# Graph layer: compares against digits held in PSUM, and an output stage that is one three-batch pipeline

## The diff under test

Three edits. In `place_edges` ScalarE copies the 16 low digits of a group, for both directions, to a PSUM tile `pD` as 32-bit values, and the low-digit comparison of VectorE reads them there. In the same loop the halves of Wa are loaded, added and stored as `wsum` in HBM, one half of one type per group for 38 groups. `store_sums` and `output` become one block: `W` is loaded from `wsum`, GpSimd gathers as soon as the sums are stored and runs five batches ahead of the scatters, and the loop step of VectorE holds the first normalisation of batch m, the start of the second of m-1 and the end of the second of m-2, with a square root for each.

```diff
 place_edges, ScalarE
+            def digits(g):
+                for d in range(2):
+                    if not (isinstance(g, int) and g == 0):
+                        act.wait_ge(s_ohl[d], g)
+                for d in range(2):
+                    last = nc.scalar.activation(pD[:, d, :], piece[d][:, 0, bass.ds(g * SG, SG)], ACT.Copy)
+                last.then_inc(s_dig, 1)
...
             def body(g, par, i, more):
+                if more:
+                    digits(g + 1)
                 act.wait_ge(s_scat[par], i * (16 * SG))
 place_edges, VectorE
             def low_digits(d, par, col):
-                nc.vector.tensor_tensor(oh_lo[:, par, d], bc(piece[d][:, 0, bass.ds(col, SG)], 1, P), k.ramp16[:], ALU.is_equal).then_inc(s_ohl[d], 1)
+                nc.vector.tensor_tensor(oh_lo[:, par, d], bc(pD[:, d, :], 1, P), k.ramp16[:], ALU.is_equal).then_inc(s_ohl[d], 1)
...
+            def half_sums(h, i):
+                dve.wait_ge(s_wl[h], 32 * (i + 1))
+                nc.vector.tensor_tensor(wa[h][:, 0, :], wa[h][:, 0, :], wa[h][:, 1, :], ALU.add).then_inc(s_wa[h], 1)
+            with dve.Fori(0, S.T) as i:
+                for par in range(2):
+                    body(2 * i + par, par, i, True)
+                    half_sums(par, i)
...
 store_sums and output, now one output(); the queue of SyncE
                 sp.dma_start(joint[0:(NO - 1) * P, 0:OUT].rearrange("(o p) f -> p o f", p=P),
                              t[:, 0:NO - 1, 0:OUT]).then_inc(s_o, 16)
             sp.dma_start(joint[(NO - 1) * P:N, 0:OUT], t[0:S.LAST, NO - 1, 0:OUT]).then_inc(s_o, 16)
-            sp.wait_ge(s_o, 32 if NO > 1 else 16)
-                nc.scalar.dma_start(W[:, c], Wa[:, c * P:(c + 1) * P, :].rearrange("t p n -> p t n")).then_inc(s_w, 16)
-                nc.scalar.dma_start(W2[:, c], Wa[:, OUT + c * P:OUT + (c + 1) * P, :].rearrange("t p n -> p t n")).then_inc(s_w, 16)
-            nc.vector.tensor_tensor(W, W, W2[:], ALU.add).then_inc(s_wr, 1)
+            sp.wait_ge(s_o, STORED)
+            for c in range(OC):
+                sp.dma_start(W[:, c], wsum[:, c * P:(c + 1) * P, :].rearrange("t p n -> p t n")).then_inc(s_w, 16)
             for j, of in enumerate((gamma, beta)):
                 sp.dma_start(par[:, :, j * IN:(j + 1) * IN], bc(of, 0, P)).then_inc(s_par, 16)
 GpSimd
             def gathers(n):
                 if n >= RB:
-                    pool.wait_ge(s_z, n - RB + 1)
+                    pool.wait_ge(s_m1, n - RB + 1)
...
-            for n in range(RB - 1):
+            pool.wait_ge(s_o, STORED)
+            for n in range(RB + 1):
                 gathers(n)
             for n in range(NBT):
-                if n + RB - 1 < NBT:
-                    gathers(n + RB - 1)
+                if n + RB + 1 < NBT:
+                    gathers(n + RB + 1)
                 pool.wait_ge(s_z, n + 1)
 ScalarE
                 if m:
-                    act.wait_ge(s_m2, m)
+                    act.wait_ge(s_m1, m)
                     for j in range(B):
...
+                    act.wait_ge(s_q1, m)
+                    nc.scalar.activation(root1[(m - 1) % 2][:], dev[:, 1, :], ACT.Sqrt, scale=1.0 / IN, bias=eps[:]).then_inc(s_r1, 1)
                 if m < NBT:
...
-                act.wait_ge(s_var, m + 1)
-                nc.scalar.activation(root[:], var[:], ACT.Sqrt).then_inc(s_root, 1)
+                    act.wait_ge(s_q0, m + 1)
+                    nc.scalar.activation(root0[:], dev[:, 0, :], ACT.Sqrt, scale=1.0 / IN, bias=eps[:]).then_inc(s_r0, 1)
 VectorE
-            for m in range(NBT + 1):
-                n = m - 1
+            for m in range(NBT + 2):
+                a, b = m - 1, m - 2
+                if 0 <= a < NBT:
+                    dve.wait_ge(s_r0, a + 1)
+                    last = nc.vector.reciprocal(inv[:, 0, :], root0[:])
+                if b >= 0:
+                    dve.wait_ge(s_r1, b + 1)
+                    last = nc.vector.reciprocal(inv[:, 1, :], root1[b % 2][:])
+                if 0 <= a < NBT:
+                    for j in range(B):
+                        last = nc.vector.scalar_tensor_tensor(out=v[a % 2][:, j, :], in0=u[:, j, :], scalar=inv[:, 0, j:j + 1], in1=x[:, j, :],
+                                                              op0=ALU.mult, op1=ALU.add, accum_out=total[:, 1, j:j + 1])
...
+                if b >= 0:
+                    if b >= 2:
+                        dve.wait_ge(s_sc[b % 2], 16 * B * (b // 2))
+                    for j in range(B):
+                        last = nc.vector.tensor_scalar(z[b % 2][:, j, :], v[b % 2][:, j, :], mean1[b % 2][:, j:j + 1], inv[:, 1, j:j + 1],
+                                                       ALU.add, ALU.mult)
+                    last.then_inc(s_z, 1)
```

More of the change, by code:

```diff
@@ L612, in place_edges @@
         bq = s.sb("bq", [1, 3 * S.TD])
+        wa = [s.sb(f"wa{h}", [P, 2, S.IN]) for h in range(S.OC)]
+        s_wl, s_wa, s_ws = [[s.sem(f"{n}{h}") for h in range(S.OC)] for n in ("wl", "wa", "ws")]
+        assert S.OC == 2 and S.T < NG // 2 - 1
         s_none, s_clear, s_wb, s_blk, s_edge, s_tab, s_ang, s_two = [
@@ L624, in _, with halves, half_sum @@
         def _(sp):
+            def halves(q):
+                t, h = divmod(q, S.OC)
+                if t:
+                    sp.wait_ge(s_ws[h], 16 * t)
+                for a in range(2):
+                    sp.dma_start(wa[h][:, a, :], Wa[t, a * S.OUT + h * P:a * S.OUT + (h + 1) * P, :]).then_inc(s_wl[h], 16)
+            def half_sum(q):
+                t, h = divmod(q, S.OC)
+                sp.wait_ge(s_wa[h], t + 1)
+                sp.dma_start(wsum[t, h * P:(h + 1) * P, :], wa[h][:, 0, :]).then_inc(s_ws[h], 16)
             def attributes(g):
@@ L653, in _ @@
                 attributes(g)
+                if 2 <= g - 2 < S.T * S.OC:
+                    halves(g - 2)
+                elif g == 2:
+                    halves(0)
+                    halves(1)
+                if 0 <= g - 3 < S.T * S.OC:
+                    half_sum(g - 3)
                 while part < PARTS and NG * part <= g * PARTS:
@@ L667, in _ @@
             sp.wait_ge(s_ang, 16 * 4 * S.G)
+            for h in range(S.OC):
+                sp.wait_ge(s_ws[h], 16 * S.T)
         @block.scalar
@@ L679, in counters @@
                 nc.scalar.activation(cur[:, d, 0, :], whole[:, d, :], ACT.Copy, scale=128.0, bias=-128.0 * MAGIC).then_inc(s_cur[d], 1)
+            def digits(g):
[5 more added lines that the diff above has]
+                last.then_inc(s_dig, 1)
+            digits(0)
             transposed(0, 0)
@@ L857, in body @@
                 assert n_link[0] == PER, n_link
-            in_turns(dve, NG, body)
+            def half_sums(h, i):
[5 more added lines that the diff above has]
+                    half_sums(par, i)
+            with dve.Fori(S.T, NG // 2 - 1) as i:
+                for par in range(2):
+                    body(2 * i + par, par, i, True)
+            body(NG - 2, 0, NG // 2 - 1, True)
+            body(NG - 1, 1, NG // 2 - 1, False)
             link, _ = chain(dve, s_end)
@@ L1591, in _, with output @@
                 nc.vector.tensor_tensor(sums[:, :, a:a + w], sums[:, :, a:a + w], old[:, :, b:b + w], ALU.add)
-def store_sums(nc, k, S, total, joint, W, Wa, ba, b3, ones3, free):
-    OUT, NO, N, OC = S.OUT, S.NO, S.N, S.OC
+def output(nc, k, S, sums, free, W, wsum, joint, ba, gamma, beta, out):
+    T, OUT, IN, B, NBT, N, OC, NO = S.T, S.OUT, S.IN, S.B, S.NBT, S.N, S.OC, S.NO
     AW = S.VW + S.H
-    t = total[:].rearrange("p (o f) -> p o f", f=AW)
+    RB = 4
+    t = sums[:].rearrange("p (o f) -> p o f", f=AW)
@@ L1600, in store_sums @@
     with ExitStack() as ctx:
[L1601 to L1605, removed]
-        less = s.sb("less", [3, 2])
-        s_o, s_w, s_wr, s_b, s_part = s.sem("o"), s.sem("w"), s.sem("wr"), s.sem("b"), s.sem("part")
+        s = Scope(nc, ctx, "out")
+        flat = sums[:, 0:T * 2 * IN]
+        par = flat.rearrange("p (t n) -> p t n", t=T)
@@ new lines, in output @@
+        b3 = s.sb("b3", [3, T * IN], BF16)
+        ones3 = s.sb("ones3", [3, P], BF16)
+        assert RB * B * (OUT + IN) <= S.NT * (S.H + 1)
+        rows = free[:].rearrange("p t f -> p (t f)")[:, 0:RB * B * (OUT + IN)].rearrange("p (n b f) -> p n b f", n=RB, b=B)
+        row = [rows[:, n] for n in range(RB)]
+        aT = [s.sb(f"aT{n}", [P, B, OUT]) for n in range(2)]
+        work = s.sb("work", [P, 6, B, IN])
+        y, u, v, z = work[:, 0], work[:, 1], [work[:, 2 + n] for n in range(2)], [work[:, 4 + n] for n in range(2)]
@@ new lines, in output @@
+        raw = work[0:3].rearrange("p n b f -> p (n b f)")[:, 0:T * IN]
+        parts = s.sb("parts", [P, T * IN], BF16)
+        part = parts[0:3, :]
+        sq = parts[:].bitcast(F32)[:, 0:2 * B * IN].rearrange("p (a j n) -> p a j n", a=2, j=B)
+        assert 6 * B >= T
+        less = s.sb("less", [3, 2])
+        eps = s.sb("eps", [P, 1])
+        total = s.sb("total", [P, 2, B])
```

(76 more changed lines are left out.)

32 lines of the change are left out of this document (23 added, 9 removed).

## The computation

```python
def _L0_gnn_ref(x, node_type, edge_index, edge_attr, Wk, bk, Wq, bq, Wv, bv, Wa, ba, gamma, beta, w_time, b_time):
    row, col = (edge_index[0], edge_index[1])            # 200000 edges, col sorted; 6250 nodes, 256 wide
    K = typed_linear(x, Wk, bk, node_type)               # one of 19 weight matrices per node, 192 wide
    Q = typed_linear(x, Wq, bq, node_type)
    V = typed_linear(x, Wv, bv, node_type)
    e0, e1, e2 = [time_emb(edge_attr[:, c], w_time, b_time) for c in range(3)]   # cos(log(t + 1) * w + b), 32 wide
    att, v = edge_msgs(K[row], Q[col], V[row], e1, e2)
    att_i, v_i = edge_msgs(K[col], Q[row], V[col], e2, e1)
    att = seg_softmax(att, col, n)
    att_i = seg_softmax(att_i, row, n)
    res = concat([(v * att[:, :, None]).reshape(-1, H * DK), e0], axis=1)
    res_i = concat([(v_i * att_i[:, :, None]).reshape(-1, H * DK), e0], axis=1)
    agg = segment_sum(res, col, n) + segment_sum(res_i, row, n)                  # 256 wide
    o = typed_linear(concat([agg, agg], axis=1), Wa, ba, node_type)              # Wa: 19 x 512 x 256
    y = o + x
    yn = (y - y.mean(-1)) / sqrt(y.var(-1) + LN_EPS)
    return yn * gamma[node_type] + beta[node_type]

x = _layernorm(x + _L0_gnn_ref(x, node_type_19, stack([src, dst]), edge_attr_5, ...), axis=-1)
```

## Baseline

| what | us |
|---|---|
| timed, median of 3 | 8318.28 |
| the profiled execution's own time | 8307.89 |
| its span | 8306.2 |
| GpSimd over 500 to 1700 us (57 groups placed): scatters busy / idle, all of it its own issue | 906.1 / 294.7 |
| the same stretch, VectorE busy of 1200.0 | 912.9 |
| the same stretch, ScalarE waiting for landed scatters | 204.8 + 152.3 |
| a scatter with no low-digit comparison beside it | 0.96 |
| low-digit comparison, 128x2048 bf16, two to a group | 1.216 |
| `store_sums`: first issue to the barrier's end | 7970.9 to 8030.6 |
| gamma and beta (`par`): issue to landing | 8031.0 to 8057.0 |
| loop of `output`, from there to the end | 8057 to 8306 |
| in 8058 to 8306: VectorE busy / GpSimd busy, of 248.0 | 149.2 / 128.2 |

### Its profile

The page is one execution under the profiler, slowest core; times in us unless marked ns, Lnnn a source line. Parts: engine busy times, 40 slices in busy tenths (PEclk is TensorE's granted clock), DMA queues, the critical chain, the costliest instruction groups (busy, mean ns, idle before and its releaser), DMA issues. The chain is left out here.

```text
span 8306.2 us, 132567 instructions
## 1 busy us (share of the span) xinstructions
PE 5525.8 (67%) x34300; PEld 3963.4 (48%) x34301; DVE 6021.8 (72%) x8969; ACT 4415.5 (53%) x12513; POOL 5863.6 (71%) x6077
## 2 busy tenths in 40 slices
PE   7766666666666766766767667724777772599944
PEld 6456666666663333333333333313555551488833
DVE  8377777777777888778878877854666662788865
ACT  0144444444445666666666666624666661488833
POOL 3667777777777777777777777756777773388835
PEclk5877777777778888888888888867999996799967
DMA  2553334333336898988889888977999999599952
GB/s 77 184 177 116 110 109 131 110 110 110 113 106 221 291 298 295 294 294 293 295 293 292 294 294 292 291 179 266 392 389 388 388 387 121 132 288 288 288 196 87
DMA packets 1538065, 1926.85 MB, mean 232 GB/s; under 512 B 428201, under 2 KB 1343379, under 8 KB 1537563
## 3 DMA queue, kind: packets, MB, share of 16 engines
q1 hardware_dynamic: 1038814, 1009.21, 39.7%
q0 software_dynamic: 255392, 674.52, 25.5%
q10 hardware_dynamic: 243616, 240.92, 8.5%
HBM read 1085.11 MB, written 867.87 MB: 235 GB/s over the span
## 5 line engine op out<-in xcount | busy, mean ns | idle before, releaser
L1141 PE MATMUL exch_pG<-far_tab,exch_ohT 128*128 x3328 | 1627.0, 642 | 634.5 <-ACT exch_kc L1056 631.7
L1002 POOL DMA_INDIRECT exch_row<-table,exch_of x1664 | 1597.5, 960 | 554.7 <-issue 524.9
L888 POOL DMA_INDIRECT recs<-place_rec,place_addr x1568 | 1572.6, 1003 | 538.6 <-issue 505.3
L1518 PE MATMUL sum_pS<-sum_row,sum_oh 128*128 128x260 f32 x6656 | 1628.4, 404 | 436.8 <-DVE edge_acc L1568 338.3
L1518 PEld LDWEIGHTS sum_pS<-sum_row,sum_oh 128*128 128x128 f32 x6656 | 1297.5, 200 | 767.4 <-DVE edge_acc L1568 413.6
L1141 PEld LDWEIGHTS exch_pG<-far_tab,exch_ohT 128*128 128x128 f32 x3328 | 745.0, 230 | 1465.6 <-issue 1421.7
L1216 POOL DMA_INDIRECT bys<-sum_pb x960 | 941.0, 980 | 313.9 <-issue 281.5
L1536 ACT ACTIVATE sum_off<-kept_ramp,sum_neg 128x128 f32<-128x128 f32 x3120 | 953.5, 387 | 97.7 <-POOL sum_neg L1473 97.7
L1055 ACT ACTIVATE exch_pb<-exch_pG 128x192 f32<-128x192 f32 x1664 | 551.5, 331 | 462.3 <-PE exch_pG L1141 395.4
L1216 POOL DMA_INDIRECT bys<-exch_pb x624 | 640.8, 1027 | 205.5 <-issue 161.5
L716 PE MATMUL place_pA<-place_t_lo 128*128 128x128 f16 x3136 | 310.8, 258 | 627.6 <-ACT place_t_lo L673 624.7
(11 more groups left out here) (323 smaller groups left out, 11930.0 us busy)
## 6 DMA issues: line engine op xcount, KB each, us to landing
bys<-place_none SPq DMA_DIRECT2D x52, 4224.0 KB
spill<-exch_row SPq DMA_DIRECT2D x208, 1024.0 KB, 5.6
sum_row<-bys SPq DMA_DIRECT2D x208, 1024.0 KB
sum_row<-spill ACTq DMA_DIRECT2D x206, 1024.0 KB
mid<-exch_pb SPq DMA_DIRECT2D x208, 660.0 KB
sum_pb<-mid SPq DMA_DIRECT2D x192, 660.0 KB
exch_row<-table,exch_of POOLq DMA_INDIRECT x1664
recs<-place_rec,place_addr POOLq DMA_INDIRECT x1568
```

What stands on the lines that cost most here:

```text
L888: nc.gpsimd.indirect_dma_start(recs, bass.IndirectOffsetOnAxis(addr[:, par, t:t + 1], 0), rec[:, par, t, :], None).then_inc(s_scat[par], 16)
L1002: nc.gpsimd.indirect_dma_start(row[q][:, t, TD:TD + S.TW], None, table, bass.IndirectOffsetOnAxis(of[q][:, t:t + 1], 0)).then_inc(s_row[q] ...
L1141: nc.tensor.matmul(pG[t % 3][:, 0:GW], ohT[ring(j, 2)][:, t, :], flat[:, bass.ds(tiles[t] * GW, GW)], start=True, stop=True).then_inc(s_ga ...
L1518: last = nc.tensor.matmul(pS[j % SETS * HG + t // 2][:, 0:AW], oh[h][:, t, :], row[j][:, t, :], start=(t % 2 == 0), stop=(t % 2 == 1))
```

## A guess before measuring

GpSimd was taken to set the pace in placing and to be able to bind the output loop; 67 us from placing plus 75 us from the output stage gave 142 us, less a little: 8182 us, range 8153 to 8222.

## On the chip

Run time went down by 1.3%.

The changed kernel took 8214.32 us (median of 4 runs, 8209.78 to 8218.48) against 8318.86 us for the kernel before (median of 4 runs, 8316.07 to 8329.97): 104.5 us less, ratio 0.9872 with a 95% interval of 0.9858 to 0.9887. The span of its profiled execution is 8208.1 us, 98.1 us less than before; the executions of one kernel differ by up to 14 us, which covers the 6 us between the two differences.

The account below looks back on a forecast made before the run.

Parts of the forecast that it names:

- both mechanisms: Placing: scatters no longer stretched by the low-digit comparison, 67 us; output stage: less work ahead and GpSimd binding, 75 us.
- The sum: Whole kernel: 67 us from placing plus 75 us from the output stage, 142 us, less a little for an imperfect pipeline.
- the output stage: End of the kernel: second load of Wa, its 10.3 us addition and a barrier go, GpSimd can bind; 75 us earlier.
- The first scatter: Output stage: par at about 8040, the first z about two steps of 9 us later, near 8062.
- GpSimd's batch: Output loop: four gathers and four scatters take GpSimd 10.55 us when nothing makes it wait, against 13.8 us before.
- The scatters in placing: Placing: the mean scatter of 1.003 us is 43 ns above the undisturbed one; over 1568 scatters 67 us would go.
- The length of the comparison: Placing, VectorE: the low-digit comparison from PSUM takes 2.3 us for 2048 elements, 2 us more per group.
- The step that failed: Placing: ScalarE's wait of some 6 us a group covers the longer comparison and the small copies, loads and sums of Wa.
- The price of the sums: Placing: the small loads and sums of Wa are covered by ScalarE's wait of some 6 us a group.
- The strongest case for slower: Placing: slack outgrown, VectorE becomes the pace, a group lengthens by 1 us, 98 us in all: 8345 us; chance of slower 0.03.

## Afterwards

### Why the prediction was right, and which term was off

Forecast were 8182 us and a range of 8153 to 8222; measured were 8214.3. The direction and both mechanisms were right. The sum was 142 us, trimmed to 136; 104.5 came, three quarters of it, and the time lies 8 us inside the upper end of the range. One term was mis-sized.

**The main cause of the gain is the output stage.** It took 335.3 us in the profile before and 260.9 after, 74.4 less; the prediction had 75. Two parts make it. The smaller one, 15.8 us, lies ahead of the loop: from the first issue to the first output scatter it now takes 83.9 us, not 99.7. The second load of Wa, its addition of 10.3 us and a barrier are gone from there; which of them gave how much was not tested apart. The larger one, 58.6 us, is the loop: over twelve batches one takes 11.06 us, where the kernel before took 14.1 and GpSimd stood 7 us for VectorE's result in front of every second batch. It needs the lead of the gathers: with them three batches ahead of the scatters, and the rest of the change kept, a batch took 24.4 us and the kernel 8402.1 us, slower than before the change. With a lead of four it took 12.35 us, with five 11.06. One turn (scatters, gathers, landing, TensorE, normalisation) lasts 24.0 us, and the lead sets how many turns overlap, until GpSimd's own work binds. So the three-batch step of VectorE without the longer lead is a loss. The longer lead with the old two-batch step was not run, and how much of the 58.6 us it would give alone is open.

**Two errors in that term cancelled.** The first scatter was expected 91 us into the stage and came after 84; from there to the end 169 us were expected and 177 measured. That 75 met 74.4 is luck. The second error is GpSimd's batch: it was taken at 10.55 us, from two batches of the kernel before, and took 11.06, since in the new order VectorE's additions of beta run while GpSimd scatters. Without them a batch took 10.62 us.

**The scatters in placing: gained as forecast, two thirds given back.** The prediction read 43 ns of stretching per scatter, 67 us in all, and laid it to the comparison of two SBUF operands. That held: GpSimd's busy time in placing fell by 68.6 us. (The stretched scatters span 1.12 to 1.45 us over 900 to 1700 us, not 1.28 to 1.43; the sum didn't use this.) With the digits compared in the same 32-bit form and the same 2.28 us, but from SBUF, the kernel took 8429.2 us, 118 us over the kernel before; so it is PSUM as the operand's place that frees GpSimd. The length of the comparison, 2.3 us by estimate, measured 2.28.

**The step that failed** is the sentence that ScalarE's wait of 6 us a group covers the longer comparison and the small copies, loads and sums of Wa. It did not cover them, and placing fell by 26.7 us, not 67:

- 19.1 us went at the seams of groups, in 38 gaps of 0.80 us in place of 0.30. ScalarE's wait was not slack of GpSimd. In the kernel before, the addresses of a group were ready only 1.5 us before GpSimd wanted them in one of two groups, in which ScalarE loads activation tables on its way (1.28 us each), and 4.1 us in the others. Of those 1.5 us the faster scatters used 0.9 and the longer path to the addresses 0.6. What is left is a loop through GpSimd itself: the last scatter of a group ends, 1.3 us later ScalarE starts the next group but one, 18.9 us after that its addresses are written, 0.8 us later its first scatter goes. That is 21.0 us, over the 20.5 that sixteen undisturbed scatters and their pauses take. ScalarE still waits 4.0 us a group, because it waits for that same GpSimd. With its wait moved to the middle of a group all 38 gaps went and placing fell by 22.8 us; with the same edit and the digits in SBUF nothing was gained (0.9932 of the kernel before, beside 0.9939).
- 19.4 us went at the start. VectorE's first sum of two halves of Wa waited 27.0 us for its load, which SyncE issued only 2.7 us before it landed, behind other loads, and the ranking behind it in VectorE's queue stood. The price of the sums was taken as their duration (0.42 us each), not as the wait in front of the first. With the sums begun four groups later placing fell by 15.2 us.
- 3.4 us more went in rare longer gaps in GpSimd's issue. A further 2.5 us went ahead of the first scatter, where the first comparisons are longer: with the digits in PSUM alone it was 2.2 us.

The strongest case for slower, VectorE as the pace of placing at 1 us a group, did not come: its waits for ScalarE shrank from 256.7 to 116.5 us in the stretch of 1200, but not to nothing.

With both losses mended the kernel took 8143.5 us beside 8211.1 for the changed kernel on the same chip, 0.9804 of the kernel before. Of those 67.5 us, 43 lie in placing; 18 come from another stage, told below, and are no part of the repair; the rest is not explained.

### What to carry to other kernels

Where GpSimd issues DMAs and sets the pace, look for scatters longer than their floor (0.96 us here) and for the VectorE instruction beside them: here one with both inputs in SBUF made GpSimd stand until it ended, and moving one small input to PSUM freed GpSimd though that instruction grew from 1.22 to 2.28 us. A wait that is released by the bottleneck itself is no reserve for work: count the loop's length against the bottleneck's own time, for the longest kind of group and not the mean. In a pipeline with an in-order queue, count how many turns the lead of the loads lets overlap (one, two and three turns gave 24.4, 12.35 and 11.06 us a batch here); deepening the compute steps by one batch uses up one batch of lead. And work slipped into a queue must not be reached before its data.

### What the runs showed of the hardware

**Two SBUF inputs stop a scatter; they don't slow it.** Over 900 to 1700 us of the kernel before, the 76 scatters that start while a comparison of 1.22 us runs take 1.12 to 1.45 us, and each ends 0.81 to 0.84 us after the comparison. The 76 in which the comparison begins while they run take 0.96. With the 32-bit digits in SBUF 69 scatters take 2.12 to 2.52 us beside the comparison of 2.28 us, and end 0.82 to 0.85 us after it. The Trainium skill (SBUF — State Buffer, "Who interferes with whom") reports that `tensor_tensor` did not stall DMAs in the original probe. The indirect DMAs here are stalled by it, up to 2.52 us instead of 0.96, and the measurement decides.

**The same stage has two rhythms, 18 us apart.** From its first addition to its last the second summing took 756.4 to 759.9 us in eleven profiled executions (756.8 before, 759.0 after, 756.4 with the digits in PSUM alone), and 740.6 and 740.8 us in the two kernels with the sums of Wa begun later, though its code is the same in all. First the changed kernel, then the one with the later sums:

```profile
7401.11 0.94 POOL L1533 TENSOR_TENSOR sum_row<-sum_row,crd_crd 128x448 f32<-128x448 f32 x1
7401.71 1.75 DVE L1610 TENSOR_TENSOR sum_row<-sum_row,crd_crd 128x1344 f32<-128x1344 f32 x1
7401.99 1.52 POOL L1525 COPY sum_neg<-edge_less 128x8 f32 x1
```

```profile
7200.92 1.55 DVE L1610 TENSOR_TENSOR sum_row<-sum_row,crd_crd 128x1344 f32<-128x1344 f32 x1
7200.94 2.32 POOL L1533 TENSOR_TENSOR sum_row<-sum_row,crd_crd 128x448 f32<-128x448 f32 x1
...
7203.21 0.18 POOL L1525 COPY sum_neg<-edge_less 128x8 f32 x1
```

In the first, GpSimd's multiplication comes before VectorE's, and the copy behind it, for which ScalarE waits, is held for 1.5 us. In the second, VectorE comes first by 0.02 us, GpSimd's multiplication takes 2.32 us, and the copy is free at 0.18. Why the two kernels with the later sums fell into the second stays open; no run set the rhythm by itself.

**The granted clock of TensorE fell in placing** from 0.74 to 0.68 over 500 to 1700 us, as means of a clock that changes between its levels of 1.2 and 2.4 GHz, while TensorE was busy for 849 us instead of 773 and stood 96.2 us for the longer comparison. With the digits back in SBUF it was 0.74 again. With ScalarE's wait moved to the middle of a group it was 0.63, and placing was 22.8 us shorter still, so the lower clock by itself did not set the pace. How much of the 0.6 us by which the path to the addresses grew is TensorE's was not tested.
